# Cross-attention and ternary feed-forward: another order of the work ahead of the first batch

## The edit

Only the order of calls differs. In the load queue, Wv goes behind tile 0 of x and ahead of tiles 1 to 3. TensorE computes the values of batch 0 right behind its keys and turns all four token tiles after that. VectorE takes the moments of tiles 0 to 3 and centres them, and then splits the keys of batch 0; the moments of tiles 4 to 6 stand ahead of query split 0, and their centring ahead of query split 1. Query split 4 leaves the middle of the row maxima of batch 0 and follows them. In batch 0 of the loop, split 6 follows the fourth maximum, and split 7 follows the copy of the maxima. The ten query chunks that stood behind the first ten row scores are spread evenly over all sixteen.

```diff
@@ load queue
             load_ctx(0)
-            for t in range(4):
+            load_x(0)
+            sp.dma_start(wv_sb[:, :, :], wv.rearrange("(c p) n -> p c n", p=P)).then_inc(wv_in, 16)
+            for t in range(1, 4):
                 load_x(t)
-            sp.dma_start(wv_sb[:, :, :], wv.rearrange("(c p) n -> p c n", p=P)).then_inc(wv_in, 16)
@@ VectorE
-            split_k(0)
             for t in range(4):
                 moments(t)
                 if t > 0:
                     centre(t - 1)
             centre(3)
+            split_k(0)
+            for t in range(4, NT):
+                moments(t)
             split_q(0)
             for t in range(4, NT):
-                moments(t)
+                centre(t)
             split_q(1)
-            for t in range(4, NT):
-                centre(t)
             split_q(2)
             split_q(3)
             split_k(1)
...
             for h in range(H):
                 read_max(0, h)
-                if h == 7:
-                    split_q(4)
             split_max(0)
             copy_max(0)
+            split_q(4)
             split_q(5)
...
                         read_max(b + 1, h)
-                        if b == 0 and h in (4, 12):
-                            split_q(6 + h // 8)
+                        if b == 0 and h == 3:
+                            split_q(6)
...
                     copy_max(b + 1)
+                    if b == 0:
+                        split_q(7)
@@ TensorE
             keys(0)
-            pe.wait_ge(id_in, 16)
-            turn_x(0)
             pe.wait_ge(wv_in, 16)
             values(0, V_BANK0)
-            for t in range(1, 4):
+            pe.wait_ge(id_in, 16)
+            for t in range(4):
                 turn_x(t)
...
                 row_scores(0, h)
-                if h < 10:
-                    queries(4 + h // 4, (h % 4,))
+
+                if 10 * (h + 1) // H > 10 * h // H:
+                    n = 10 * h // H
+                    queries(4 + n // 4, (n % 4,))
```

## The computation

```python
Q = (layernorm(x) @ Wq).reshape(b, 112, 4, 4, 32) / sqrt(32)
K = (ctx @ Wk).reshape(b, 375, 4, 32)
V = (ctx @ Wv).reshape(b, 375, 4, 32)
scores = einsum('bqghd,bkgd->bghqk', Q, K) + slope[head] * (k - q)
w = softmax(where(mask, scores, min))
x = x + einsum('bghqk,bkgd->bqghd', w, V).reshape(b, 112, 512) @ Wo
xn = layernorm(x)
gate, up = split(xn @ ternary(w_gate_up).T)      # groups of 64 weights
x = x + rms_norm(silu(gate) * up) @ ternary(w_proj).T
```

## Where the time went without the edit

| | |
|---|---|
| time, median of 3 runs | 423.8 us (423.28 to 426.95) |
| profiled execution, time / span | 420.17 / 418.4 us |
| TensorE matmul, busy | 378.0 us (90%) |
| VectorE, busy | 308.4 us (74%) |
| ScalarE, busy | 171.2 us (41%) |
| first row score of batch 0 starts | 44.02 us |
| first score of batch 0 starts | 62.35 us |
| first score of batch 1 starts | 84.49 us |

### Profiler output for the unedited kernel

How to read it: one execution, slowest core, us unless ns; L and a number is a source line. 1 busy time by engine, 2 the same in 40 slices (tenths; PEclk the granted TensorE clock), 3 DMA queues, 4 the chain that set the end, 5 groups by cost and what they waited for, 6 DMA issues and landing times.

```text
span 418.4 us, 5481 instructions
## 1 busy us (share of the span) xinstructions
PE 378.0 (90%) x1942; PEld 194.3 (46%) x1962; DVE 308.4 (74%) x583; ACT 171.2 (41%) x312; POOL 64.1 (15%) x68
## 2 busy tenths in 40 slices
PE   7699778899999999998999999969999799599996
PEld 2546434464545555553344555535444343254442
DVE  0548566778878788877687889979858889889601
ACT  1123105454646455533265364436543533434200
POOL 4210000010101101010031033323322223300000
PEclk9699999999999999999999999989999899799999
DMA  8921925242939384040057000000000000001101
GB/s 240 312 74 33 180 58 193 71 127 80 205 103 206 108 191 122 2 123 2 1 76 126 2 1 2 0 1 2 0 1 2 0 0 2 1 0 52 50 25 52
DMA packets 27144, 29.53 MB, mean 71 GB/s; under 512 B 2598, under 2 KB 22214, under 8 KB 27116
## 3 DMA queue, kind: packets, MB, share of 16 engines
q1 hardware_dynamic: 22512, 22.64, 18.3%
q0 software_dynamic: 4176, 6.29, 8.8%
q10 hardware_dynamic: 428, 0.24, 0.3%
HBM read 23.42 MB, written 1.84 MB: 60 GB/s over the span
## 4 chain that ended last, share of the span: by engine, by line
PE 48%; DVE 26%; issue 8%; ACT 6%; SPq 5%; DMA 5%; POOL 0%; POOLq 0%; ACTq 0%; DVEq 0%
PE bank L1022 12%; PE bank L917 6%; PE bank L1062 5%; DVE row_max L568 4%; PE bank L810 4%; PE bank L876 4%; DVE wqo L743 4%; DMA kq_st<-max_sb 3%; PE bank L845 3%; PE bank L857 3%; PE bank L878 3%; SPq L239 2%; DVE w_hat L623 2%; DVE ec_sb L749 2%; SPq L245 2%
## 5 line engine op out<-in xcount | busy, mean ns | idle before, releaser
L1022 PE MATMUL bank<-q_part,w_sb 128*128 128x384 f16 (+1 forms) x512 | 103.6, 361 | 4.3 <-DVE w_sb L627 3.2
L568 DVE TENSOR_REDUCE row_max<-bank 112x1 f32<-112x375 f32 x128 | 64.9, 542 | 33.8 <-PE bank L857 33.8
L1022 PEld LDWEIGHTS bank<-q_part,w_sb 128*128 128x128 bf16 x512 | 50.7, 100 | 55.6 <-issue 5.4
L424 ACT ACTIVATE ec_sb<-bank 125x448 f32<-125x448 f32 x96 | 50.4, 546 | 44.6 <-PE bank L878 44.6
L352 POOL TENSOR_TENSOR ssq<-ssq,sq_sb 128x384 f32<-128x384 f32 (+1 forms) x30 | 35.8, 1194 | 60.3 <-ACT sq_sb L493 59.8
L857 PE MATMUL bank<-kq_st 106*112 106x375 bf16 x128 | 37.1, 328 | 6.2 <-DVE row_max L568 3.1
L876 PE MATMUL bank<-kq_st 98*125 98x448 bf16 x96 | 35.3, 368 | 5.7 <-DMA kq_st<-max_sb 3.7
L437 ACT ACTIVATE w_scale<-bank 128x512 bf16<-128x512 f32 x48 | 26.3, 595 | 27.0 <-remote 17.7
L878 PE MATMUL bank<-kq_st 106*125 106x448 bf16 x96 | 33.9, 353 | 0.0
L326 POOL TENSOR_TENSOR xo_t<-xo_t,q_rest 128x448 f32<-128x448 f32 x8 | 9.3, 1167 | 146.5 <-DVE q_rest L597 146.5
L1062 PE MATMUL bank<-w_sb,ec_sb 128*128 128x512 bf16 x126 | 28.0, 379 | 0.7 <-DVE ec_sb L749 0.6
(11 more groups left out here) (90 smaller groups left out, 495.5 us busy)
## 6 DMA issues: line engine op xcount, KB each, us to landing
ec_sb<-ctx_t SPq DMA_DIRECT2D x8, 750.0 KB, 6.7
kq_st<-q_part SPq DMA_DIRECT2D x48, 112.0 KB, 3.1
kq_st<-k_part SPq DMA_DIRECT2D x48, 93.8 KB, 2.8
w_sb<-w_gu POOLq DMA_DIRECT2D x4, 1024.0 KB, 10.8
w_sb<-w_proj POOLq DMA_DIRECT2D x1, 2048.0 KB, 15.7
x_sb<-x SPq DMA_DIRECT2D x7, 256.0 KB, 7.8
out<-wqo SPq DMA_DIRECT2D x7, 256.0 KB, 2.0
wqo<-wq SPq DMA_DIRECT2D x1, 1024.0 KB, 10.0
```

The lines of the kernel that those rows point to most:

```text
L424: act.activation(e_v[:, c, g, :], bank[SC[u % 2]][0:KC, 0:RS], ACT.Exp).then_inc(exp_done, 1)
L568: dve.tensor_reduce(row_max[:, h:h + 1], bank[MX[h % 3]][0:S, 0:NKEY], AX_X, ALU.max).then_inc(mx_read, 1)
L1022: last = pe.matmul(bank[to][:, 0:width], w_gu_v[:, j // JM, c, col:col + P], x2t[:, half, c, first:first + width], start=(c == 0 and half ...
```

## Measured

Run time went down by 3.6%.

The changed kernel takes 410.63 us (median of 4 runs, 408.64 to 411.05), the kernel before beside it 425.38 us (4 runs, 423.28 to 428.04). The ratio is 0.964, with a 95% interval of 0.957 to 0.971: it is 14.8 us faster.

What follows compares the result with a forecast made beforehand. Up to batch 0's first scores the kernel was taken as one chain paced by VectorE and TensorE's queue order. Gains of 7.7 + 2.8 + 3 = 13.5 us, less 1, gave 411.3 us, range 407.5 to 416.5.

Steps and rivals of the forecast that it cites:

- The start: Kernel start to first row score: row scores start at 36.3 us, 7.7 us earlier, including 6.1 us gained at the queries.
- the allowance of 1 us for later landings and a partly low clock: Whole forecast: 1 us taken off the 13.5 us sum of gains for later landings and a partly low clock.
- The values matmul: Start, batch 0: values fill the gap behind the keys, which end at 9.0 us, and end near 12.5 us.
- this danger: TensorE's longer pause before the queries leaves half clock for all 12.3 us of them; about 429 us; slower has chance 0.02.
- Landing of tile 1: Start: Wv lands at 9.3 us; moments begin some 2.3 us earlier, when x tile 0 lands.
- VectorE's queue ahead of the row scores: Query splits: moments 4 to 6 are done in the wait ahead of split 0, so TensorE sets the pace; 31.2 us.
- Row maxima: First row score to the maxima's transpose: 13.6 us becomes 10.8 with the tail, 2.8 us gained.
- Batch 0: Batch 0 of the loop: one split fills VectorE's idle time, the other follows the maxima; 3 us gained.

## Looking back

### Why the time came out near the prediction, and where its steps did not

**Main cause.** Up to the first batches the kernel is one chain between TensorE and VectorE, and the new order takes VectorE's work and a TensorE matmul out of it. With TensorE's early pauses filled by dummy matmuls (their results are not used) in both orders, so that the clock plays little part, the old order takes 418.76 us and the new one 407.93. These 10.8 us hold 0.7 us that the dummies cost the old order, and in its trace 1.6 us of a low clock that they left. The order alone is therefore worth 9 to 10 us, an estimate that a second comparison bears out: executions of the old order without dummies at a mean granted clock of 0.975 had spans of 418.2, 418.4 and 419.1 us, two of the new order at 0.974 had 409.2. The stages add up to the same: about 4.4 us up to the first row score, 2.9 in the row maxima and 2.2 in batch 0 are 9.5. Without dummies the timed difference was 14.8 us (425.38 to 410.63). The remaining 5 us or so are TensorE's clock: its pauses in the old order are followed by stretches at the lower level. The new order removes one of its own accord, behind the row maxima, and leaves one at the start. Of the four traces with the old row maxima and no dummies, three have the lower clock right behind the maxima (from 54, 57 and 57 us); of the three with the new row maxima none has.

**The total.** 411.3 us was forecast (407.5 to 416.5) and 410.63 measured. The forecast took 12.5 us off 423.8, the runs show 14.8 off 425.38. That the two totals are so close is in part luck, as two errors in the size of the clock cancel: the new order lost more to it at the start than was allowed for, and the old order had lost more to it behind the row maxima than the one profile showed.

**The start was forecast at 7.7 us up to the first row score; the first trace of each kernel shows 3.7.** The step that failed is the allowance of 1 us for later landings and a partly low clock: the clock alone took 3.3 us. The values matmul did fill the gap behind the keys (8.98 to 11.76 us, forecast to end near 12.5). But between it and the queries TensorE was then idle for 3.15 us in five pauses, the clock fell to 1.2 GHz at 16 us, and the 32 matmul instructions of the queries took 14.7 us instead of 12.3. With five small dummies in those pauses they took 12.27 us, and the first row score came at 37.0 us, near the 36.3 of the forecast. So the forecast's reordering of waits was right but for a late tile of x, and its price for the clock was too low. With the pauses of the old order filled too, its first row score comes at 41.37 us and not 44.02: of the 7 us between 44.02 and 37.0, about 4.4 are the order and 2.7 the low clock of the old start. The Trainium skill, page "TensorE: Matmul & The Clock Gate", Part 1, says that the lower clock is the default and that activity lifts it. On activity the traces agree, at 0.50 granted behind 2 us with 0.94 us of matmuls and at 1.00 with the pauses filled; the default they do not bear out, as the first microsecond of the span, ahead of TensorE's first matmul, is at 1.00. The forecast had named this danger, with all queries at half speed; only 2.4 us of it came.

**Landing of tile 1.** Wv landed at about 8.1 us, ahead of the 9.3 of the forecast, and cost nothing. The forecast let the moments run without a stop from the landing of tile 0. They began at 7.19 us, earlier than it had them, but VectorE then waited 2.27 us for tile 1 of x, which the move of Wv had put 256 KB further back. The last of the four tiles was centred 1.4 us earlier than before (16.0 against 17.5 us), not 2.3. From 7.2 to 10.6 us the transfers brought 248 GB/s.

**VectorE's queue ahead of the row scores** was forecast to stop setting the pace, and did: in the new trace query split 3 begins right after ScalarE's copy of the fourth product, behind a wait of 0.86 us, where in the old order VectorE had been busy without a gap. That part of the 7.7 us was there.

**Row maxima, forecast 2.8 us.** The stage fell from 13.6 to 10.7 us, in the changed kernel and with this part alone: 2.9. The forecast missed what lay behind the stage. In a second trace of the old kernel (an execution of 426.7 us, 2 above its median), pauses of 0.40 and 1.50 us around the last maxima are followed by the lower clock from 57 to 65 us, and the next twelve query matmul instructions take 7.71 us; behind the new maxima they take 4.78. This part alone brought 6 us (418.32 us against 424.27) and not 2.9. The profile that the forecast was read from was of an execution of 420.2 us, at a granted clock of 0.975, without this stretch; 25 of 36 later runs of the same kernel had 0.964 or less. That the other 3 us of the timed gain are this stretch fits the traces, but was not measured apart.

**Batch 0, forecast 3 us.** It measured 2.2: 22.1 to 19.9 us, the same in the changed kernel and with the two splits moved alone. From the first score of the batch to the transpose of the next maxima the forecast's 3 us came (17.1 to 14.0 us). But 0.8 us was given back at the end, where a new wait appears: the first score of batch 1 waits 0.68 us for the transfer of the maxima. They were copied at 70.2 us, but the queue that issues transfers was busy with seven others for batch 2, which start only behind the last score of batch 0, and came to the maxima's at 72.54 us. Timeline of the queue in the changed kernel:

```profile
68.00 0.67 SPq L249 DMA_DIRECT2D kq_st<-mask_less  x1
68.71 1.85 SPq L245 DMA_DIRECT2D kq_st<-k_part  x3
70.61 1.89 SPq L239 DMA_DIRECT2D kq_st<-q_part  x3
72.54 0.67 SPq L254 DMA_DIRECT2D kq_st<-max_sb  x1
```

The same transfer in the kernel before:

```profile
81.14 0.67 SPq L254 DMA_DIRECT2D kq_st<-max_sb  x1
```

From the last score to the first of the next batch this takes 7.6 us (68.0 to 75.6). In the old order the transfer, issued at 81.14 us, had landed before the values matmul ended at 84.5 us, and the queue did not show. It does show in the two traces of the old order that have a low clock in batch 0, where the first score of batch 1 waits for this transfer too.

**What stays open.** The three parts, each alone, gave ratios of 0.985 (the start), 0.984 (the row maxima) and 0.993 (the two splits in batch 0, over all ten runs); their product is 0.963, and the whole gave 0.964 (0.957 to 0.971). That agrees with parts that add up, but the intervals are too wide to show it. The start alone gained 6.1 us by time and 3.7 in the first pair of traces, and no experiment says where the other 2.4 are. They may be clock: its execution at a granted clock of 0.975 had a span of 415.2 us, 3 to 4 below the old order at the same clock. A stretch near 195 us, in the loop and far from the change, was there in the second trace of before and missing in the first, behind the same instructions, and what sets it off was not tried. Nor was a Wv load behind tile 1 of x.

### What to carry to other kernels

Price a reordering by stages, from the wait that ends last in each, and then ask of each pause that stays or appears on TensorE whether dense float32 matmuls follow it: here five pauses of 0.3 to 0.8 us cost about 3 us of clock, a third of what the reordering itself brought, and five small dummy matmuls gave it back. Before resting a sum on one trace, compare its execution time and granted clock with the timed runs; when it is faster than all of them, the missing time may be clock that the change will also move. To part order from clock, fill the pauses in both orders and compare those, with an eye on the low stretches that remain.

### What the runs showed of the hardware

- TensorE's clock fell behind pauses that were short. In the old kernel none of those around the last row maxima was over 1.50 us, and the granted clock was at 0.50 from 58 to 64 us. In the changed kernel five pauses of 0.33 to 0.80 us were enough, with 0.63 to 1.12 us of matmuls between them: the granted clock was 0.50 from 16 to 22.5 us, and 1.00 there with dummies in the pauses.
- The same instructions met the lower clock in one execution and not in another. The last twelve query matmul instructions of the old kernel took 4.78 us in one trace and 7.71 in the next, and the values matmul ahead of the first queries 4.75 and 3.71. The Trainium skill, page "TensorE: Matmul & The Clock Gate", Part 1, says that the activity is judged in step with a clock of its own, which a kernel's start does not reset, so that the number of slow matmuls varies between runs. These traces agree that it varies; the reason they do not show.
- A transfer that is small can wait for the engine that issues it: seven issues took 4.4 us (68.00 to 72.50 us of the changed kernel), and the one for the maxima, ready at 70.2 us, came eighth.
